# A four-layer 3x3 convolution on one core: weight copies on VectorE, half of the first sums on ScalarE, variance about a center taken early, one TensorE loop, SyncE's moves issued first

## What was changed

Five things change. The copies of the new weights into `weights` move from GpSimd to VectorE, where they stand ahead of the eviction of a phase's last chunk. In resident phases the center of the squares is a group's mean over the first eviction of the phase, summed by a small matmul of its own, and the variance is put right by the square of the difference of mean and center on VectorE, in place of a chain of five instructions on GpSimd. TensorE has one loop over turns in place of a loop over phases with one over turns in it. Of the 12 sums of an image that has just arrived, the odd chunks go from VectorE to ScalarE. SyncE queues a chunk's moves ahead of the stores and loads of the same step.

```diff
--- before.py
+++ after.py
-ARRIVING = Plan(False, 24, 28, NW, 6, 6, 7, (6, 6, 7, 7, 8, 8, 9, 9, 10), 10, 10, 7)
-
-
-SUMS = {6: {9: (0, (0,)), 10: (0, (1,)), 11: (0, (2, 3))},
-        7: {0: (0, (4, 5)), 1: (0, (6, 7)), 2: (0, (8,)), 3: (0, (9,)), 4: (0, (10,)), 5: (0, (11,)), 7: (1, (0,))},
-        0: {0: (1, (1, 2)), 1: (1, (3, 4)), 2: (1, (5, 6)), 3: (1, (7, 8)), 4: (1, (9, 10)), 5: (1, (11,))}}
+ARRIVING = Plan(False, 25, 28, NW - 1, 6, 6, 7, (6, 6, 7, 7, 8, 8, 9, 9, 10), 10, 10, 7)
+
+CENTER, TAKE_CENTER = 6, 1
+
+SUMS = {6: {9: (0, 0), 11: (0, 2)},
+        7: {0: (0, 4), 1: (0, 6), 2: (0, 8), 4: (0, 10), 7: (1, 0)},
+        0: {0: (1, 2), 1: (1, 4), 2: (1, 6), 3: (1, 8), 4: (1, 10)}}
+ALL_SUMMED = 5
...
             def phase(k, jobs):
                 for i in range(NC):
+                    ahead = i + MOVE_AHEAD
+                    move(k + ahead // NC, ahead % NC)
                     for job, p, c, pair, ago in jobs.get(i, []):
                         if job == "store":
                             store(p, c, pair, k - ago)
                         else:
                             load(p, c, pair)
-                    ahead = i + MOVE_AHEAD
-                    move(k + ahead // NC, ahead % NC)
...
+            def fresh_by(p, d, image):
+                return fresh_act, SQ * (2 * image + p) + d + 1
+
+            def fresh_sum(p, d, n, image, source):
+
+                act.wait_ge(*source)
+                before = SQ * n + d
+                if not isinstance(before, int) or before:
+                    act.wait_ge(squared, before)
+                nc.scalar.activation(dump[:, 0:CH], chunk(p, 2 * d + 1), ACT.Identity,
+                                     accum_out=sums[p][:, 2 * d + 1:2 * d + 2]).then_inc(fresh_act, 1)
...
+                            fresh_sum(buffer, d, target, image, arrived(buffer, 2 * d + 1, image))
+                            square(buffer, d, target, L * image, arrived(buffer, 2 * d, image), arrived(buffer, 2 * d + 1, image),
+                                   fresh_by(buffer, d, image))
...
-            def fresh_sum(p, c, source, number):
-
+            def fresh_sum(p, c, image, source):
                 dve.wait_ge(*source)
                 nc.vector.tensor_reduce(sums[p][:, c:c + 1], chunk(p, c), AX.X, ALU.add).then_inc(fresh_summed, 1)
                 if c == 0:
-                    dve.wait_ge(fresh_summed, number + 1)
-                    take_center(p, CH)
-
-            def take_center(p, elements):
-                nc.vector.tensor_scalar(center[p][:, :], sums[p][:, 0:1], -1.0 / elements, None, ALU.mult).then_inc(centered[p], 1)
+                    dve.wait_ge(fresh_summed, NC // 2 * (2 * image + p) + 1)
+                    nc.vector.tensor_scalar(center[p][:, :], sums[p][:, 0:1], -1.0 / CH, None, ALU.mult).then_inc(centered[p], 1)
+
+            def all_summed(p, image):
+                dve.wait_ge(fresh_summed, NC // 2 * (2 * image + p + 1))
+                dve.wait_ge(fresh_act, NC // 2 * (2 * image + p + 1))
+                sum_lanes(p, NC)
+
+            def take_center(p, number):
+
+                dve.wait_ge(center_out, number)
+                nc.vector.tensor_scalar(center[p][:, :], ps[:, MEANS, 2:3], -float(LANE) / (CB * TW * PARTS[0][1]), None,
+                                        ALU.mult).then_inc(centered[p], 1)
...
+            def take_delta(p, number):
+
+                nc.vector.tensor_scalar(delta[:, :], ps[:, MEANS, 0:1], center[p][:, :], None, ALU.add).then_inc(delta_ready, 1)
+                dve.wait_ge(delta_ready, 2 * number + 1)
+                nc.vector.tensor_scalar(delta2[:, :], ps[:, MEANS, 0:1], center[p][:, :], delta[:, :], ALU.add, ALU.mult).then_inc(delta_ready, 1)
+
+            def take_var(n, number):
                 dve.wait_ge(stat_out, 3 * n + 2)
-                nc.vector.tensor_scalar(vareps[:, :], ps[:, MEANS, 1:2], EPS, None, ALU.add).then_inc(taken, 1)
+                if number is None:
+                    nc.vector.tensor_scalar(vareps[:, :], ps[:, MEANS, 1:2], EPS, None, ALU.add).then_inc(taken, 1)
+                else:
+                    dve.wait_ge(delta_ready, 2 * number + 2)
+                    nc.vector.tensor_scalar(vareps[:, :], ps[:, MEANS, 1:2], EPS, delta2[:, :], ALU.add, ALU.subtract).then_inc(taken, 1)
+
+            def switch_weights(n):
+
+                dve.wait_ge(wnext_ready, WEIGHTS * (n + 1))
+                for half, used, ready in ((1, odd_step, odd_ready), (0, even_step, even_ready)):
+                    for kx in range(KK):
+                        taps = slice(4 * C * kx, 4 * C * (kx + 1))
+                        dve.wait_ge(used, thirds(NW * n - 1, kx))
+                        nc.vector.tensor_scalar(weights[half][:, :, taps], wnext[:, :, taps], 1.0, None, ALU.mult, ALU.add,
+                                                accum_out=spare[:, KK * half + kx:KK * half + kx + 1]).then_inc(ready, 1)
...
+                    take_delta(o, (CYCLE - 2) * pair + q - 1)
                 for i in range(NC):
+                    if i == NC - 1 and (more or q < CYCLE - 1):
+                        switch_weights(n)
                     evacuate(p, i, k)
-                    if i == 0 and q < CYCLE - 2:
-                        dve.wait_ge(*evacuated(k, 0))
-                        take_center(p, 2 * CB * TW)
+                    if i == TAKE_CENTER and q < CYCLE - 2:
+                        take_center(p, k + 1)
                     if i in SUMS.get(q, {}):
-                        buffer, chunks = SUMS[q][i]
+                        buffer, c = SUMS[q][i]
                         image = pair + (q != 0)
-                        for c in chunks:
-                            if more or buffer == 1 and q == 0:
-                                source = arrived(buffer, c, image)
-                            else:
-                                source = evacuated(k if buffer == p else k - 1, c)
-                            fresh_sum(buffer, c, source, NC * (2 * image + buffer) + c)
-                            if c == NC - 1:
-                                dve.wait_ge(fresh_summed, NC * (2 * image + buffer + 1))
-                                sum_lanes(o, NC)
+                        if more or buffer == 1 and q == 0:
+                            fresh_sum(buffer, c, image, arrived(buffer, c, image))
+                        else:
+                            fresh_sum(buffer, c, image, evacuated(k if buffer == p else k - 1, c))
+                    if not plan.resident and i == ALL_SUMMED:
+                        all_summed(o, pair + (q != 0))
                     if i == plan.take_mean:
                         take_mean(n)
                     if i == plan.total:
                         total_squares(o, n)
                     if i == plan.take_var:
-                        take_var(n)
+                        take_var(n, (CYCLE - 2) * pair + q - 1 if plan.resident else None)
...
             def make_weights(n, layer):
                 pool.wait_ge(prep, PREP * (n + 1))
+                if not isinstance(n, int) or n:
+                    pool.wait_ge(odd_ready, KK * n)
+                    pool.wait_ge(even_ready, KK * n)
...
-            def switch_weights(n):
-
-                pool.wait_ge(wnext_ready, WEIGHTS * (n + 1))
-                for half, used, ready in ((1, odd_step, odd_ready), (0, even_step, even_ready)):
-                    for kx in range(KK):
-                        taps = slice(4 * C * kx, 4 * C * (kx + 1))
-                        pool.wait_ge(used, thirds(NW * n - 1, kx))
-                        pool.sem_inc(pool_passed, 1)
-                        nc.gpsimd.tensor_copy(weights[half][:, :, taps], wnext[:, :, taps]).then_inc(ready, 1)
...
                     if i == plan.pool:
-                        variance(o, n)
+                        if plan.resident:
+                            pool.sem_inc(linked, CHAIN)
+                        else:
+                            variance(o, n)
                         make_scale(o, n)
...
-                        if plan.resident and ahead == NC + 3:
-                            switch_weights(n)
...
-                    if more:
-                        switch_weights(n)
...
-            def sum_var(n):
-                pe.wait_ge(linked, CHAIN * (n + 1))
-                nc.tensor.matmul(ps[:, MEANS, 1:2], group_m, svar[:, :], start=True, stop=True).then_inc(stat_out, 1)
+            def sum_var(n, resident=False):
+                if resident:
+                    pe.wait_ge(totaled, n + 1)
+                else:
+                    pe.wait_ge(linked, CHAIN * (n + 1))
+                nc.tensor.matmul(ps[:, MEANS, 1:2], group_m, (total if resident else svar)[:, :], start=True, stop=True).then_inc(stat_out, 1)
+
+            def sum_center(k, image):
+                pe.wait_ge(banks_free, 2 * NC * k + 2 * SETS + 1)
```

(119 more changed lines are left out.)

## The program it belongs to

```python
def _conv_ref(x, W):                       # one layer's convolution
    b, cin, h, w = x.shape
    cout, _, kh, kw = W.shape
    mask = (x >= 0).astype(x.dtype)
    att = mask.reshape(b, cin, kh, h // kh, kw, w // kw).mean(axis=(3, 5))
    att = att.reshape(b, cin, kh * kw)
    att = kh * kw * jax.nn.softmax(att, axis=2) - 1.0
    att = 1.0 + jax.nn.sigmoid(att).reshape(b, cin, kh, kw)
    wmod = W[None, :, :, :, :] * att[:, None, :, :, :]
    ...
    y = jax.vmap(conv_one)(x, wmod)        # 3x3, stride 1, padding 1
    return y

def _gn(v, G=8, eps=1e-5):
    B_, C_, H_, W_ = v.shape
    g = v.reshape(B_, G, C_ // G, H_, W_)
    m = jnp.mean(g, axis=(2, 3, 4), keepdims=True)
    s = jnp.var(g, axis=(2, 3, 4), keepdims=True)
    return ((g - m) / jnp.sqrt(s + eps)).reshape(v.shape)

x = x + _L0_conv_ref(_gn(x), L0_conv_W)
x = x + _L1_conv_ref(_gn(x), L1_conv_W)
x = x + _L2_conv_ref(_gn(x), L2_conv_W)
x = x + _L3_conv_ref(_gn(x), L3_conv_W)
```

## Where the time went without the edit

| | before |
|---|---|
| time, median of 3 runs | 4395.8 us (4382.85 to 4399.79) |
| the profiled execution's own time | 4390.06 us |
| its span in the profile | 4387.4 us |
| TensorE matmuls busy | 3483.2 us (79%) |
| VectorE busy | 3197.6 us (73%) |
| ScalarE busy | 3152.2 us (72%) |
| GpSimd busy | 3188.4 us (73%) |
| granted clock of TensorE, mean | 0.945 |
| data moved by DMA | 921.44 MB, of which 154.75 MB read from and 150.99 MB written to HBM |

### Its profile

The page is one execution under the profiler, slowest core; times in us unless marked ns, Lnnn a source line. Parts: engine busy times, 40 slices in busy tenths (PEclk is TensorE's granted clock), DMA queues, the critical chain, the costliest instruction groups (busy, mean ns, idle before and its releaser), DMA issues.

```text
span 4387.4 us, 260047 instructions
## 1 busy us (share of the span) xinstructions
PE 3483.2 (79%) x111208; PEld 1794.8 (41%) x111208; DVE 3197.6 (73%) x5105; ACT 3152.2 (72%) x2326; POOL 3188.4 (73%) x2191
## 2 busy tenths in 40 slices
PE   4788778887788867888678886688866988769886
PEld 2444334443344433444334443344433444334443
DVE  8777677776777757777577775877757777577777
ACT  6788558885588855888557885688746887478874
POOL 4788657886578865888558885688856888568884
PEclk9999889998999998999889998899998999889999
DMA  7567986669866798677986779866797667977777
GB/s 258 136 166 169 304 276 145 163 164 313 265 153 163 165 321 254 150 170 169 323 247 150 165 179 326 240 155 161 185 328 224 159 165 191 331 206 168 168 191 237
DMA packets 307733, 921.44 MB, mean 210 GB/s; under 512 B 49184, under 2 KB 61600, under 8 KB 307488
## 3 DMA queue, kind: packets, MB, share of 16 engines
q1 hardware_dynamic: 307488, 919.39, 76.6%
HBM read 154.75 MB, written 150.99 MB: 70 GB/s over the span
## 4 chain that ended last, share of the span: by engine, by line
PE 33%; issue 21%; SPq 17%; DVE 13%; POOL 9%; DMA 6%; ACT 1%; DVEq 0%; POOLq 0%; ACTq 0%
PE ps L667 32%; DMA ring<-stage 6%; DVE over L456 6%; DVE image L418 5%; POOL stage L613 5%; SPq L250 4%; SPq L219 3%; SPq L251 3%; SPq L226 3%; SPq L232 2%; POOL normed L607 1%; DVE sums L432 1%; SPq L237 1%; SPq L253 1%; PE ps L693 0%
## 5 line engine op out<-in xcount | busy, mean ns | idle before, releaser
L667 PE MATMUL ps<-ring,weights 64*32 64x512 f16 x110688 | 3403.8, 393 | 742.0 <-DMA ring<-stage 328.4
L613 POOL TENSOR_TENSOR stage<-normed,stage 128x1536 f16<-128x1536 f32 x768 | 2320.3, 3033 | 516.1 <-ACT stage L345 471.8
L667 PEld LDWEIGHTS ps<-ring,weights 64*32 64x32 f16 x110688 | 1714.2, 93 | 2337.3 <-issue 1611.5
L418 DVE SCALAR_TENSOR_TENSOR image<-ps,image 128x1024 f32<-128x1024 f32 (+1 forms) x1536 | 1433.5, 955 | 791.4 <-PE ps L667 776.1
L345 ACT ACTIVATE stage<-image,shift,scale 128x1536 f16<-128x1536 f32 x768 | 1288.8, 1681 | 415.2 <-DMA ring<-stage 411.6
L456 DVE TENSOR_SCALAR_CACHE_REDUCE over<-image,mean 128x2048 uint8<-128x2048 f32 x585 | 1370.9, 2343 | 11.5 <-DVE negmean L443 3.6
L326 ACT ACTIVATE dump<-image,center 128x3072 bf16<-128x3072 f32 x392 | 1111.9, 2836 | 85.0 <-DVE center L438 38.9
L333 ACT ACTIVATE normed<-image,shift,scale 128x1536 f32<-128x1536 f32 x448 | 746.3, 1666 | 584.1 <-POOL stage L613 374.4
L607 POOL TENSOR_SCALAR normed<-image,scale,shift 128x1536 f32<-128x1536 f32 x320 | 521.2, 1629 | 27.8 <-issue 27.7
L432 DVE TENSOR_REDUCE sums<-image 128x1 f32<-128x1536 f32 x205 | 351.9, 1747 | 20.2 <-issue 20.2
L600 POOL COPY weights<-wnext 128x128 f16<-128x128 f16 x384 | 105.1, 292 | 134.4 <-PE ps L667 124.7
(11 more groups left out here) (38 smaller groups left out, 546.9 us busy)
## 6 DMA issues: line engine op xcount, KB each, us to landing
ring<-stage SPq DMA_DIRECT2D x768, 386.0 KB, 4.6
ring<-stage SPq DMA_DIRECT2D x768, 289.5 KB, 4.0
image<-x_dram SPq DMA_DIRECT2D x192, 768.0 KB, 8.5
out_dram<-image SPq DMA_DIRECT2D x192, 768.0 KB, 8.6
ring<-stage SPq DMA_DIRECT2D x768, 96.5 KB, 3.4
ring<-stage SPq DMA_DIRECT2D x256, 24.1 KB, 3.9
ring<-zero_dram SPq DMA_DIRECT2D x128, 24.1 KB, 2.3
dense<-dense_dram SPq DMA_DIRECT2D x1, 384.0 KB, 3.2
```

The source lines that it names most:

```text
L418: nc.vector.scalar_tensor_tensor(out=rows, in0=ps[:, bank + first:bank + end, :].rearrange("p j x -> p (j x)"), scalar=1.0 / WSCALE, in1=rows,
L613: nc.gpsimd.tensor_tensor(staged(1, c), by_third(normed[c % 2][:, :]), staged(0, c), ALU.subtract).then_inc(low_done, 1)
L667: yield nc.tensor.matmul(ps[32 * quad:32 * quad + 32, bank, :].rearrange("p (b w) -> p b w", w=TW), weights[half][HALF * half:HALF * half ...
```

## On the chip

New time over old: 0.966, so faster.

| | before | after |
|---|---|---|
| median | 4393.31 us, 4 runs (4382.85 to 4399.79) | 4243.66 us, 4 runs (4238.15 to 4246.9) |
| ratio to before | | 0.966, 95% interval 0.9638 to 0.9682 |
| span in the profile | 4387.4 us | 4245.1 us |
| VectorE, ScalarE, GpSimd busy | 73%, 72%, 73% | 74%, 78%, 71% |

The change takes 150 us off; 160 us were forecast. In the lines of after, L710 is the convolution's matmul (L667 before), L743 the counts' matmul (L693), L735 the variance's (L689), L739 the new small matmul for the center, L500 VectorE's copy of weights (GpSimd's L600).

What follows compares the result with a forecast made beforehand. Two limits alternate: TensorE in resident phases, DMA engines then VectorE around the change of images; TensorE's waits were removable. 110 + 25 + 40 + 15 - 30 = 160 us off gave 4236 us, range 4110 to 4370.

Steps and rivals of the forecast that it cites:

- the one that was put first: TensorE's waits for weights copied by GpSimd, 182 us in 69 waits: moving the copies to VectorE takes 110 us off.
- Weights: At the copies of new weights: VectorE mostly stands ready when a half of the old ones comes free; 110 us off.
- The penalty of 30 us: At the eviction blocked behind VectorE's weight copies: new waits there give back 30 us.
- The variance chain: On GpSimd, costing 45 us, mostly in resident phases, where it goes: 25 us off.
- The loop: On TensorE: one loop saves a nested entry a phase but computes more indices; no gain counted.
- Half of the sums on ScalarE: Twelve of a cycle's 24 sums leave VectorE, 21 us a cycle; perhaps a quarter reaches the end: 40 us off.
- SyncE's order: May shorten TensorE's 328 us of waits for moved rows, though the bytes stay in a saturated stretch: 15 us off.
- The slower end that the prediction named: VectorE, held before the copies, evicts and counts late, 2.5 us a phase: 4556 us alone; slower given 0.11.
- Its 4440 us: Time forecast for late evictions and counts on VectorE beside the gains, about 4440 us.

## Afterwards

### Why the prediction was right in its sum, and where its terms were not

The time fell by 150 us (4393.3 to 4243.7), and 160 us were forecast. The main cause is the one that was put first: TensorE no longer waits for its new weights at the end of a resident phase, one in which no image arrives (2.14 us before, nothing after). With the copies alone put back on GpSimd the kernel took 4348.1 us, 104 us more, that is 70% of the gain.

- **Weights, forecast 110 us less 30 for the blocked eviction: 104 us with both.** The step that VectorE would stand ready when the old weights came free was right. It is not that VectorE copies faster (286 ns and 83 for reading the accumulator, against 292 ns on GpSimd). GpSimd was in a 3.03 us subtraction when the weights came free, and its copies queued behind it; TensorE stood for 2.14 us. VectorE waits idle for them, ahead of its last eviction of the phase. No run put the copies ahead of that subtraction on GpSimd, so what is shown is the wait behind a long instruction, not that another engine was needed. The Trainium skill says in "GPSIMD Engine Reference", section Engine selection, that one-input elementwise work on GpSimd runs at roughly line rate; the two copy times agree with that, and they show that the engine's speed was not the point. The penalty of 30 us, for an eviction that is held up behind the copies, was not seen apart: TensorE's waits for VectorE's evictions rose by 26 us (99.3 to 125.4), but with the copies on GpSimd they were still 116.0. The net gain is 24 us above the 80 that the two terms made.
- **The variance chain, forecast 25 us: 29 us.** With GpSimd's five-step chain back the kernel took 4272.7 us, and TensorE waited 68.8 us for its result instead of 5.2.
- **The loop, forecast nothing: nothing clear for the nesting, but 39 us that came with it.** The prediction counted no gain from the loop, because new index arithmetic would eat what it saved, and so nothing of TensorE's wait for issue (98 us before, 19 after). For the loop's form that is near enough: with the nested loops back the time was 4251.2 us, 7.5 us more, with an interval that overlaps. But the rewriting also took two seldom-run statistics matmuls away from the first and the last position of a turn, a third of a phase. With those two positions put back under the single loop the kernel took 4282.6 us, and a resident phase 55.3 instead of 53.4 us. Three taken branches of 0.21 us in a row at the turn's edge paused the weight loads for 1.25 us, and the matmuls stood for 0.8 to 1.1 us at each turn's end instead of 0.12 to 0.17. The Trainium skill gives about 108 ns for a compare-and-branch in "Advanced Engine Details and Errata", section Control Flow Timing; the records here differ, 0.07 to 0.08 us where the branch is not taken and about 0.21 where it is, and the measurement decides. The step missed was to read the wait for issue by where it stood: in the trace of the kernel before it stands at the ends of a resident phase's first two turns (0.81 and 1.02 us), and the diff moved code there.
- **Half of the sums on ScalarE, forecast 40 us gained: 21 us lost.** This step had the wrong sign. VectorE's relief was real (7 to 8 us in each of phases 7 and 0, where images arrive), but it did not shorten them. With all sums back on VectorE the kernel took 4222.6 us, and those two phases together 2.1 us a cycle less. 10 of the 21 us lie in the start, where ScalarE had 3.07 us of squares for two chunks and now has 4.8 with a sum in front, so that the first chunk is normalised 5.7 us later. The forecast gave VectorE's saving a quarter and ScalarE's cost nothing.
- **SyncE's order, forecast 15 us: nothing.** With stores and loads first again the kernel took 4242.6 us. The step was that queueing moves first would shorten TensorE's wait for them. Phase 6 gains 3.0 us from the order and phases 7 and 0 lose 3.3. In phases 6 and 7 the DMA engines are 93 to 96% busy, so it looks as if the wait was only passed on; that is argued, not shown.
- **Not foreseen: phases 7 and 0 became 9.5 us a cycle longer.** In phase 7 this is largely what phase 6 gained: the two together, with the DMA engines 93 to 96% busy, took 172.0 us before, 171.1 after, and 171.1 also with the copies of the weights back on GpSimd, where phase 6 is 3.7 us longer and phase 7 3.6 shorter. So what the copies gain in phase 6 does not last. Why phase 0 is 4.9 us longer stays open. With one part put back alone, phases 7 and 0 together became shorter by 5.2 us (the places of the two statistics), 4.0 (the copies), 3.3 (the order), 2.1 (the sums), 1.4 (the loop) and 0.9 (the variance). That is more than 9.5 in all, so these shares overlap; each comes from one profiled execution, in which the two phases vary by 1 to 3 us from cycle to cycle. Of the 5.2 us TensorE's wait for the counts, which come a window earlier, makes up 1.6 us a phase (95 instead of 70 us in all).

The parts taken back one at a time add up to 104 + 39 + 29 + 8 - 21 - 1 = 158 us against 150 measured, so in the whole time little is left for parts that help or hinder one another, though in phases 7 and 0 they do. The forecast of the sum was better than its terms, and that is in part luck: 55 us expected of the sums and the order did not come and the sums took 21 more, while 39 us of the statistics' places, which nobody had counted, 24 more from the weights and some from the loop and the variance made up for them. The main term and its mechanism were right.

The slower end that the prediction named, VectorE held up at the copies so that it evicts and counts late, did not come: in a resident phase TensorE waits only 1.2 to 1.8 us for moved rows and 0.2 for issue after the change. Its 4440 us beside the gains does not follow from its terms either: 4556 less the gains of 190 us is 4366, and less the net 160 is 4396.

### What to carry to other kernels

Give a short operation that releases the bottleneck engine to an engine that stands idle at that moment, not to one that is free on average; the timeline around the wait shows which that is. Read a wait "for issue" by its place, and look there for gaps that the profile puts under another name: branches at both sides of a loop's edge add up into one gap, and moving a seldom-run statement one step inward can close most of it, though the work behind it may then wait longer in the phases that need it. Before work moves between two engines, ask what the receiving engine delays there, above all at the start, where nothing overlaps it.

### What the runs showed of the hardware

In all kernels' records a branch on TensorE's sequencer took about 0.21 us where it was taken (code skipped, or the loop gone round again) and 0.07 to 0.08 us otherwise. With one alone at a turn's end the matmuls of a resident phase stood for 0.12 to 0.17 us; with three in a row and the waits of the new turn they stood for 0.8 to 1.1 us, while the weight loads paused for 1.25 to 1.6. A sum of 1536 elements took ScalarE 1.47 us and 0.19 for its accumulator, and 0.19 us idle before the square that waits for it; VectorE took 1.75 us for the same.
